# VectorE reads the first y-off bank between the two score products, and the decay of the state is set after the reads

**Profile.** One profiled execution on the slowest core, in us unless ns is written; L12 is line 12 of the kernel. 1 busy time (PEld: TensorE's weight loads), 2 busy tenths in 40 slices (PEclk: granted clock), 3 DMA queues, 4 the chain that ended last, 5 costly groups with the idle time before them and its releaser, 6 DMA issues.

```text
span 1499.2 us, 23344 instructions
## 1 busy us (share of the span) xinstructions
PE 1462.1 (98%) x8345; PEld 1196.3 (80%) x8345; DVE 1142.1 (76%) x2521; ACT 639.8 (43%) x1300; POOL 295.2 (20%) x335
## 2 busy tenths in 40 slices
PE   7899999999999999999999999989999999999998
PEld 3688887887887878878878888778888888888887
DVE  4889898898898988988988989866645464454632
ACT  5655565465465555654654655522112021120210
POOL 1012222213212222232122122203111102111111
PEclk9999999999999999999999999999999999999999
DMA  9403213212222132132121221622201202012010
GB/s 325 152 19 127 90 39 127 80 49 92 86 92 92 37 127 86 43 123 80 67 92 62 102 93 36 254 83 92 71 15 71 85 1 84 22 64 84 3 54 29
DMA packets 56401, 124.86 MB, mean 83 GB/s; under 512 B 6438, under 2 KB 10066, under 8 KB 52188
## 3 DMA queue, kind: packets, MB, share of 16 engines
q1 hardware_dynamic: 55744, 123.27, 22.8%
q10 hardware_dynamic: 540, 0.07, 0.0%
HBM read 97.62 MB, written 25.69 MB: 82 GB/s over the span
## 4 chain that ended last, share of the span: by engine, by line
PE 90%; issue 5%; DVE 2%; POOL 1%; DMA 1%; ACT 1%; POOLq 0%; SPq 0%; DVEq 0%
PE bank L1432 27%; PE bank L2018 17%; PE bank L2048 9%; PE bank L1531 7%; PE bank L1580 7%; PE bank L1578 6%; PE bank L1521 4%; PE bank L1543 4%; PE bank L1558 2%; PE bank L1498 2%; PE bank L325 2%; PE bank L1422 1%; PE bank L1999 1%; PE bank L1470 1%; POOL ff_x_resid L1845 1%
## 5 line engine op out<-in xcount | busy, mean ns | idle before, releaser
L1853 ACT ACTIVATE silu_gate<-bank,params 128x512 f32<-128x512 f32 (+1 forms) x99 | 63.5, 642 | 367.1 <-PE bank L2018 346.3
L987 DVE SCALAR_TENSOR_TENSOR xBC<-conv_in,wconv,xBC 128x256 f32<-128x256 f32 x480 | 212.2, 475 | 6.3 <-ACT xBC L697 3.4
L1925 DVE SCALAR_TENSOR_TENSOR hidden<-bank,params,silu_gate 128x512 f32<-128x512 f32 (+1 forms) x99 | 68.3, 690 | 125.4 <-PE bank L2018 124.1
L1531 PEld LDWEIGHTS bank<-X,decay 128*128 128x128 f32 x1024 | 123.0, 192 | 22.8 <-issue 22.8
L2048 PE MATMUL bank<-W_down,hidden_high 128*128 128x512 f32 x374 | 138.9, 390 | 0.0
L606 POOL TENSOR_TENSOR X_D<-X,Drow 128x1024 f32<-128x1024 f32 x32 | 61.9, 1934 | 380.7 <-ACT X_D L781 341.0
L2018 PE MATMUL bank<-ff_h_high,W_gate 128*128 128x512 f32 (+1 forms) x352 | 132.1, 379 | 0.0
L2018 PE MATMUL bank<-ff_h_high,W_up 128*128 128x512 f32 (+1 forms) x352 | 130.9, 376 | 0.2 <-DVE hidden L1925 0.2
L2018 PE MATMUL bank<-ff_h_low,W_gate 128*128 128x512 f32 (+1 forms) x352 | 130.9, 376 | 0.0
L2018 PE MATMUL bank<-ff_h_low,W_up 128*128 128x512 f32 (+1 forms) x352 | 130.9, 376 | 0.0
L2048 PE MATMUL bank<-W_down,hidden_low 128*128 128x512 f32 x330 | 128.4, 389 | 0.0
(11 more groups left out here) (196 smaller groups left out, 3296.7 us busy)
## 6 DMA issues: line engine op xcount, KB each, us to landing
decay<-sums_scratch SPq DMA_DIRECT2D x32, 1024.0 KB, 4.7
wq_rows<-wqT SPq DMA_DIRECT2D x33, 256.0 KB, 3.9
widened_scratch<-wq_rows SPq DMA_DIRECT2D x33, 256.0 KB, 2.3
x_tile<-x SPq DMA_DIRECT2D x32, 256.0 KB, 3.0
x_resid<-x SPq DMA_DIRECT2D x32, 256.0 KB, 2.8
x_scratch<-x_resid SPq DMA_DIRECT2D x32, 256.0 KB, 2.2
ff_x_resid<-x_scratch SPq DMA_DIRECT2D x32, 256.0 KB, 4.5
out<-ff_x_resid SPq DMA_DIRECT2D x32, 256.0 KB, 2.0
```

The costliest lines, as they stand in the source:

```text
L987: nc.vector.scalar_tensor_tensor(A.xc[b][:, m, :], A.raw[:, m, j:j + SC], A.wconv[:, m, j:j + 1], A.xc[b][:, m, :], ALU.mult, ALU.add).the ...
L1531: mm = nc.tensor.matmul(ydiag[:, h * HD:(h + 1) * HD], A.L[c][:, g, :], A.X[:, g * HD:(g + 1) * HD], start=True, stop=True)
L1853: self.nc.scalar.activation(B.sg[m % 2][:, 0:size], self.gates[m % 2][:, 0:size], ACT.Silu, scale=self.T.sgate[:, m:m + 1]).then_inc(self. ...
L1925: nc.vector.scalar_tensor_tensor(hid, self.ups[m % 2][:, 0:size], self.T.sup[:, m:m + 1], B.sg[m % 2][:, 0:size], ALU.mult, ALU.mult).then ...
```

**Starting point.**

| | before |
|---|---|
| time, median of 3 runs | 1501.94 us (1501.23 to 1502.78) |
| the profiled execution's own time | 1501.06 us |
| its span in the trace | 1499.2 us |
| granted TensorE clock, share of full | 0.996 |
| PE busy (matmuls) | 1462.1 us (98%) |
| DVE busy (VectorE) | 1142.1 us (76%) |
| ACT busy (ScalarE) | 639.8 us (43%) |
| POOL busy (GpSimd) | 295.2 us (20%) |
| chain that ended last | PE 90%, issue 5%, DVE 2% |

**Task.**

```python
Y_diag = jnp.einsum('bcln,bcsn,bhcls,bcshp->bclhp', Cb, Bb, L, Xb)
decay_states = jnp.exp(A_cumsum[:, :, :, -1:] - A_cumsum)
states = jnp.einsum('bcln,bhcl,bclhp->bchpn', Bb, decay_states, Xb)
...   # a chunk's state is the one before it, decayed, plus its own
Y_off = jnp.einsum('bcln,bchpn,bhcl->bclhp', Cb, states, jnp.exp(A_cumsum))
Y = (Y_diag + Y_off).reshape(b, l, h, p)
y = (Y + Dp[None, None, :, None] * X).reshape(b, l, D_INNER) * jax.nn.silu(z)
y = y * lax.rsqrt(jnp.mean(y * y, axis=-1, keepdims=True) + 1e-05) * norm_w
return y @ W_out.T
```

**Modification.** The decay of the state leaves `read_yoff` and becomes a function of its own, `decay_S`. In `turn`, for chunk 0, the read of the first half moves ahead of the second score product, and both decays follow the second read. Everywhere else the decay is called right behind its read, as it was.

```diff
             nc.vector.tensor_tensor(heads(A.yt, f), yoff[:, 0:W].rearrange("p (h d) -> p h d", h=HH), e3(0, c, f),
                                     ALU.mult).then_inc(yoff_read, 1)
 
+        def decay_S(u, b, c, f):
+
             if u != N - 1 or c == 0:
+                wait(dve, yoff_done, u, 2 * NC, 2 * c + f + 1)
                 nc.vector.tensor_tensor(heads(A.S[1 - b], f), heads(A.S[1 - b], f), e3(1, c, f),
                                         ALU.mult).then_inc(S_step, 1)
...
             if bef:
                 mask_G(u)
                 scores(u, 0, 0)
+                read_yoff(n, u, b, 0, 0)
                 scores(u, 0, 1)
-                read_yoff(n, u, b, 0, 0)
                 read_yoff(n, u, b, 0, 1)
+                decay_S(u, b, 0, 0)
+                decay_S(u, b, 0, 1)
                 read_ydiag(u, 0, 0)
...
             if bef:
                 read_yoff(n, u, b, 1, 0)
+                decay_S(u, b, 1, 0)
...
                 read_yoff(n, u, b, 1, 1)
+                decay_S(u, b, 1, 1)
```

**Outcome.** New time over old: 0.989, so faster.

| | before | after |
|---|---|---|
| time, median of 5 runs each | 1502.23 us (1501.23 to 1502.85) | 1485.38 us (1485.13 to 1486.00) |
| ratio, 95% interval | | 0.989 (0.9879 to 0.9901) |
| span of the profiled execution | 1499.2 us | 1483.6 us |
| a turn of the mixer, turns 2 to 14, start to start | 59.12 to 59.18 us | 57.95 to 57.97 us |
| DVE busy | 1142.1 us | 1121.4 us |

A forecast was written before the change was run, and what follows sets the result against it. TensorE bounds the mixer. 13 waits of 0.93 us, 12.1 us, perhaps one or two turns more, less about 0.5 us for new small waits: 12.5 us off 1501.9, so 1489.4 us; range 1486.5 to 1496, 8 chances in 10.

The forecast's parts named there:

- The main cause: Mixer: TensorE waits 0.93 us before the second half's y-off product for VectorE's first read; moving the read ends it.
- the main term: Mixer, before the second y-off product: 13 TensorE waits of 0.93 us vanish, 12.1 us saved.
- new small waits: Place not named: about 0.5 us of new small waits, taken off the gain.
- one or two turns more: Mixer: 15 turns have this order, so perhaps one or two beyond the 13 also lose their wait.
- The second score product beside GpSimd: VectorE, strongest way to slower: held GpSimd's whole 1.95 us, TensorE waits 1.4 us; about 1509 us; slower by over 0.2%: 0.05.
- The decays behind both reads: VectorE in a mixer turn: the first decay, stretched to 1.78 us beside GpSimd's product with D, mostly escapes that stretch.

**Why the prediction was right in direction and too small.**

**The main cause was named rightly.** The prediction said that TensorE bounds the mixer and waits at one place in a turn, before the second y-off product (the state's part of the output, for the second half of the heads), until VectorE has read the first out of the bank that both use; the change lets the read run earlier and the wait vanish. It did, and this is the cause of the gain: the wait of 0.93 us is gone from the turns, 14 turns got shorter by some 1.17 us each from start to start (59.13 to 57.96), and 14 x 1.17 = 16.4 us is the measured 16.85 us (1502.23 to 1485.38) within the spread of the runs. With the read moved and the decays left as they were the kernel took 1485.3 us, like the whole change; with the decays split off and the read left in its old place it took 1502.1, like the kernel before; with VectorE untouched and TensorE's two products swapped it took 1485.9.

**The step that failed is the size of the main term**, 13 waits of 0.93 us, 12.1 us in all: the idle time that the profile shows was taken as what the waits cost. With one turn more and 0.5 us less for new small waits the prediction made 12.5 us of it. Its parts, as measured:

- The cost of one wait. The time shown as idle starts at the modelled end of the matmul before, and that end lies 0.16 us under the next matmul when nothing waits (records of 0.66 us start 0.50 us apart); the delayed product took another 0.08 us. From start to start the wait cost 1.17 us. When needless work on VectorE lengthened the wait to 2.09 us as shown, it cost 2.33 from the matmul before it to the one after the delayed product, the same 0.24 more. That is 14 x 0.24 = 3.4 us of the 4.35 us that the forecast lacked.
- The count cost next to nothing. The waits were 14, in turns 2 to 15: one of them is put down to VectorE's read and not to "issue", and stands on a line of its own in the trace of the kernel before, `PE bank L1521 <- DVE y L1114: 1.0, 1, 1.0`. The prediction did not have this line, but allowed for "one or two turns more", which covers it. Turn 1, the fifteenth with this order, has no such wait (60.54 us before, 60.63 after).
- The deduction of 0.5 us for new small waits, an estimate without a row behind it. None came: no turn from 2 to 15 got an idle time of TensorE that it did not have before, and each became shorter by 1.15 to 1.23 us.

With these, 14 x 1.17 gives 1485.5 us from the 1501.9 that were known, and the lower bound of the range, 1486.5, lay above that.

**The second score product beside GpSimd.** The prediction feared that GpSimd's product of X with D could hold the second product of the scores with the decay, on VectorE, for its whole 1.95 us, and that VectorE's lateness would then reach TensorE. It did not happen: the second score product started at 427.90, GpSimd's product with D at 429.42, and the score product ended at 429.61 after 1.71 us; the 0.5 us over the usual 1.22 came from GpSimd's operation that was under way when it began. With the read alone moved, the decay of the state stays in front of the second score product, which then ended 0.6 us later in its turn, and the turns were 57.96 us all the same. VectorE otherwise waits 0.68 us for the second y-off product, which took up that lateness, and TensorE starts on the second score product only at 434.71, behind two projection tiles, 5.1 us after its end.

**The decays behind both reads**, which were to escape part of GpSimd's stretching, did so: they took 60.3 us over the whole program in place of 72.3, and 77.2 where only the read was moved. With the score products, 7.2 us shorter, that makes most of the fall of VectorE's busy time (1142.1 to 1121.4 us). It was worth nothing, as the two runs that part the read from the decays show: VectorE only waits longer for TensorE, over the whole program 61.6 us before its reads of y-off in place of 51.5.

**What to carry to other kernels.**

Read the cost of a wait on a pipelined engine from start to start, of the instruction before the wait to the one after the delayed one, in a stretch with the wait and in one without; the idle time that a profile shows is measured from a modelled end and was too small by the same 0.24 us at both lengths of wait tried here, a quarter on top for a wait of a microsecond. Count the waits by place over all releasers, not by the largest group alone. Where two engines meet over one bank, either side's order can take the wait away, and the work that is moved along with it needs a reason of its own.

**What the runs showed of the hardware.**

- A wait of TensorE can cost far more than its length. At 0.93 us a turn the granted clock stayed at 1.00 in all the turns 2 to 15 of the kernel before; with needless work on VectorE that made the wait 2.1 us a turn, it fell behind the wait in 9 of 14 turns, in one of them to 0.50 for about 10 us, and those took 3.1 to 4.8 us more each. The four times of that kernel spread over 16 us, those of the other kernels over at most 2.2. In the kernel before it fell at the start of the mixer: over the 5.35 us behind the wait of 4.0 us ahead of turn 1 the granted clock was 0.51.
- VectorE and GpSimd hold each other up in both directions on operands that all lie in SBUF. GpSimd's operation at 425.00 (1.29 us) held the first score product, which took 2.24 us instead of 1.22; that product in turn held GpSimd's next operation, which began at 426.37 and took 2.15 us where the median of its line is 1.29. VectorE's read of a PSUM bank at 427.30 took its usual 0.68 us beside that operation. The Trainium skill, "SBUF — State Buffer", section "SBUF: two separate sides", says that a VectorE instruction with two inputs in SBUF shares ports with a GpSimd instruction that reads SBUF, and that the one that starts first keeps them for its whole length while the other is blocked. The trace agrees to 0.15 us: blocked until the other's end, the two would have taken 2.37 and 2.30 us from their starts, and they took 2.24 and 2.15.
